# The last output norms of layer 1 on ScalarE, a dummy maximum one batch later, and norm chains without gaps in the drain

**Profiler page.** One profiled execution on the slowest core, in us unless ns is written; L12 is line 12 of the kernel. 1 busy time (PEld: TensorE's weight loads), 2 busy tenths in 40 slices (PEclk: granted clock), 3 DMA queues, 4 the chain that ended last, 5 costly groups with the idle time before them and its releaser, 6 DMA issues.

```text
span 494.6 us, 9502 instructions
## 1 busy us (share of the span) xinstructions
PE 372.1 (75%) x3025; PEld 239.3 (48%) x3025; DVE 377.6 (76%) x1212; ACT 256.6 (52%) x518; POOL 160.3 (32%) x352
## 2 busy tenths in 40 slices
PE   0238899999998547999904789999999861992547
PEld 0112466666665344988901236666665430430247
DVE  7699999999983454574445999999999453799882
ACT  1110477776778217333401057777777841589950
POOL 0832244445643267400055143454531111000000
PEclk9999999999999858999965569999999995996959
DMA  8156333233312012136223211221220000000002
GB/s 222 46 145 238 110 103 99 76 104 89 103 56 63 0 49 71 52 125 226 58 74 86 64 44 52 68 72 36 65 68 4 3 2 0 0 1 0 0 2 85
DMA packets 54175, 34.14 MB, mean 69 GB/s; under 512 B 4950, under 2 KB 51030, under 8 KB 54126
## 3 DMA queue, kind: packets, MB, share of 16 engines
q1 hardware_dynamic: 48862, 29.47, 20.3%
q10 hardware_dynamic: 4240, 1.97, 1.6%
q0 software_dynamic: 1024, 2.10, 1.4%
HBM read 16.26 MB, written 10.49 MB: 54 GB/s over the span
## 4 chain that ended last, share of the span: by engine, by line
PE 49%; DVE 21%; issue 12%; ACT 6%; DMA 5%; POOL 5%; SPq 2%; ACTq 1%; POOLq 0%; DVEq 0%
PE ps L762 11%; PE ps L729 8%; PE ps L749 7%; DVE mx L647 7%; PE ps L1002 3%; PE ps L993 3%; PE ps L1242 3%; DMA qstack<-mt 3%; PE ps L1226 2%; DVE am L1132 2%; PE ps L799 2%; PE ps L825 1%; PE ps L787 1%; DMA ys_d<-on 1%; DVE kstack L1150 1%
## 5 line engine op out<-in xcount | busy, mean ns | idle before, releaser
L647 DVE TENSOR_REDUCE mx<-ps 128x2 f32<-128x512 f32 x256 | 172.5, 682 | 9.2 <-PE ps L749 8.9
L518 ACT ACTIVATE ex<-ps 128x512 f32<-128x512 f32 x256 | 137.7, 603 | 24.2 <-PE ps L729 22.9
L749 PE MATMUL ps<-kstack,qstack 122*128 122x256 bf16 x512 | 95.4, 301 | 13.4 <-DVE mx L647 8.9
L729 PE MATMUL ps<-qstack,kstack 128*128 128x256 bf16 x512 | 79.9, 277 | 4.8 <-ACT ex L518 3.2
L762 PE MATMUL ps<-ex,vpad 128*32 128x256 f32 x1024 | 68.5, 385 | 0.1
L749 PEld LDWEIGHTS ps<-kstack,qstack 122*128 122x128 bf16 x512 | 45.2, 102 | 46.2 <-DVE mx L647 34.3
L729 PEld LDWEIGHTS ps<-qstack,kstack 128*128 128x128 bf16 x512 | 46.1, 99 | 23.5 <-ACT ex L518 11.9
L762 PEld LDWEIGHTS ps<-ex,vpad 128*32 128x32 f32 x1024 | 26.7, 109 | 24.8 <-issue 11.1
L486 POOL DMA_INDIRECT ctxt<-ys_d,gslot x16 | 15.7, 981 | 49.8 <-DMA ys_d<-on 46.0
L1215 PE MATMUL ps<-c,w3t 128*128 128x512 f32 x48 | 23.5, 648 | 10.4 <-ACT w L1107 10.3
L493 POOL TENSOR_SCALAR xn<-x,nw,nmr 128x128 f32<-128x128 f32 x32 | 14.2, 451 | 50.4 <-DVE nmr L609 43.1
(11 more groups left out here) (191 smaller groups left out, 637.9 us busy)
## 6 DMA issues: line engine op xcount, KB each, us to landing
kstack<-kd SPq DMA_DIRECT2D x32, 192.0 KB, 3.0
qstack<-qparts SPq DMA_DIRECT2D x96, 64.0 KB, 2.6
w<-in_L_ffn_W SPq DMA_DIRECT2D x16, 256.0 KB, 3.0
kd<-c SPq DMA_DIRECT2D x6, 512.0 KB, 2.7
kd<-c SPq DMA_DIRECT2D x6, 384.0 KB, 3.6
ot<-xs_d SPq DMA_DIRECT2D x23, 64.0 KB, 1.8
ys_d<-on SPq DMA_DIRECT2D x23, 64.0 KB, 1.5
ctxt<-in_ctx SPq DMA_DIRECT2D x4, 256.0 KB, 6.3
```

Of the source, the lines that this page charges most:

```text
L518: C.activation(ex[:, n % 4, r, :, :], st_bank[u % 3][:, :].rearrange("p (k q) -> p k q", k=2), ACT.Exp, scale=ISQ).then_inc(sm("exp_done"), 1)
L647: V.reduce_max(mx[:, n % 2, :, r, p], a_bank[u % 3][:, :].rearrange("q (t k) -> q t k", t=2), AX.X).then_inc(sm("red_done"), 1)
L729: last = T.matmul(st_bank[u % 3][:, S * t:S * t + S], kstack[:, b % RING, r, s, P * t:P * t + P], qstack[:, b % RING, s, :], start=(t == 0 ...
L749: last = T.matmul(a_bank[u % 3][:, S * t:S * t + S], qstack[0:MROW, n % RING, p, P * t:P * t + P], kstack[0:MROW, n % RING, r, p, :], star ...
```

**Old kernel.**

| what | us |
|---|---|
| time, median of 3 runs (range) | 496.35 (496.18 to 496.38) |
| profiled execution: time, span | 496.3, 494.6 |
| PE, DVE, ACT, POOL busy | 372.1, 377.6, 256.6, 160.3 |
| chain that ended last: PE, DVE, "issue" | 49%, 21%, 12% of the span |
| chain between 411 and 418 us: the one "issue" piece | 5.16 |
| ScalarE copy of 128x256, of 128x512 | 0.37, 0.59 |
| Sigmoid's table load and its first use on ScalarE, at 403.38 | 1.28, 0.20 |
| VectorE idle before the reduction of batch 6's norm, at 406.53 | 0.29 |
| first xmag operation (L1129) starts | 417.16 |

**Task.**

```
def _layernorm(x, axis=-1, eps=1e-05):
    m = jnp.mean(x, axis=axis, keepdims=True)
    v = jnp.var(x, axis=axis, keepdims=True)
    return (x - m) / jnp.sqrt(v + eps)
...
        x = act_qdq(x)                     # scale = max |x| / 32767, over all of x
        up = act_qdq(x @ lpbq_dequant(w_up).T)
        gate = act_qdq(x @ lpbq_dequant(w_gate).T)
...
    x = x + _L0_xattn_ref(_layernorm(x, axis=-1), ctx_1024, ctx_1024, L0_xattn_w_out, L0_xattn_b_out)
    x = x + _L0_ffn_ref(_layernorm(x, axis=-1), L0_ffn_Wr, L0_ffn_W1, L0_ffn_W2)
    x = x + _L1_xattn_ref(_layernorm(x, axis=-1), ctx_1024, ctx_1024, L1_xattn_W_Q, ...)
    x = x + _L1_ffn_ref(_layernorm(x, axis=-1), L1_ffn_w_gate, L1_ffn_w_up, L1_ffn_w_down)
```

**Patch.** In layer 1 the output norms of batches 6 and 7 are applied by ScalarE at (9, 0) and (10, 0), with a scale and a bias for each partition, and no longer by Pool. The dummy maximum moves from (6, 7) to (7, 7), behind Pool's norm of batch 5. In both layers, from b = 8 on, VectorE issues all 15 steps of a batch's norm chain at (b, 0).

```diff
@@ attention_pool
-                if s == 7 and ok(b - 2):
+                if s == 7 and ok(b - 2) and (L == 0 or b - 2 not in ACT_NORMS):
                     n = b - 2
...
-                if L == 1 and (b, s) == (6, 7):
+                if L == 1 and (b, s) == (7, 7):
                     link(pool, G.partition_all_reduce(col(13), zt[:, 0:1], P, bass.bass_isa.ReduceOp.max), "pool_chain")
...
+        ACT_NORMS = (6, 7)
+
         def attention_act(act, L):
             for b, s in steps:
+                if L == 1 and s == 0 and b - 3 in ACT_NORMS:
+                    n = b - 3
+                    k = (b - 1) % 2
+                    act.wait_ge(*upto("ln_step", L, LN_LEN * (b - 1 - LNB + 1)))
+                    act.wait_ge(*upto("xn2_ready", L, n))
+                    for i in range(2):
+                        t = 2 * n + i
+                        last = C.activation(xn[:, t, :], x[:, t, :], ACT.Identity, scale=nw[:, k, 1, 2 + i:3 + i], bias=nmr[:, k, 2 + i:3 + i])
+                    last.then_inc(sm("xn2_ready"), 1)
...
@@ attention_dve
-                    if ok(b + 4) or ok(b - 2):
+                    if (ok(b + 4) or ok(b - 2)) and b < B:
                         ln_dve(dve, L, b, 2 * s + r)
+                    elif ok(b - 2) and (s, r) == (0, 0):
+                        for u in range(LN_LEN):
+                            ln_dve(dve, L, b, u)
```

**Forecast.** At the drain of both layers, with no matrix work of attention left, one thread of short dependent operations sets the time. Layer 1's minus 6.8 and layer 0's minus 1.9 sum to 8.7 us: 487.7 us, range 485.8 to 489.9.

**Outcome.** Change in run time: -1.4%.

| | before | after |
|---|---|---|
| time, median (range), 6 runs each | 496.37 us (496.18 to 501.2) | 489.19 us (487.59 to 492.02) |
| profiled execution: time, span | 496.3, 494.6 us | 489.97, 488.2 us |
| PE, DVE, ACT, POOL busy | 372.1, 377.6, 256.6, 160.3 us | 371.4, 379.8, 258.1, 158.0 us |

The ratio is 0.9855, with a 95% interval of 0.9817 to 0.9893: 7.2 us gained.

A forecast was written before the change was run, and what follows sets the result against it.

The forecast's parts named there:

- the switch between plain and custom work: Layer 1's drain, Pool: the 5.86 us ahead of the first cross-partition maximum goes off the path, minus 5.1 us.
- the dummy's new place: Layer 1, Pool: dummy after the last plain operation, near 397, so its gap ends near 403, before use; minus 5.1 us.
- Unbroken norm chains at layer 1's end: Layer 1, VectorE: batch 6's five steps run earlier, minus 0.9 us; the wait for batch 6's norm goes, minus 0.3.
- its second part: Layer 1's drain: VectorE's 0.29 us wait for batch 6's norm goes, minus 0.3 us.
- ScalarE's pair: Layer 1's last norms: two ScalarE passes take 0.5 us, against Pool's 0.88 plus 0.14 to start; minus 0.5 us.
- The Sigmoid table load: Layer 1, ScalarE, behind the norms: 1.5 us, against about 2.3 until the first operand needs it, so free.
- Layer 1 in all: Layer 1's drain: switch, unbroken chains, norm wait and ScalarE's norms together, minus 6.8 us.
- Layer 0: Layer 0's drain: Pool keeps its norms, unbroken chains bring batch 7's norm earlier, bounded by batch 6's routing; minus 1.9 us.
- TensorE's clock outside the gap: No term; the forecast named only the lower clock in the gap, 0.50, which could give a little more back.

**Why the prediction was right on the time and wrong on what carries it.**

The main cause of the measured 7.2 us: ScalarE took over the norms of batches 6 and 7, so Pool's last plain operation became batch 5's norm, some 10 us earlier. Pool's switch from such plain work to the cross-partition maximum, here called custom, took 5.79 to 6.06 us wherever nothing else held the maximum back (nine cases in seven traces), and MODIFY_POOL_CONFIG for it stood 0.2 us behind the last plain operation in all eight traces. In the kernel before it began at 410.7 us and put 5.86 us ahead of the first maximum; now it runs while Pool is idle. With ScalarE's norms alone added to the kernel before, it took 491.89 us (ratio 0.9913, 0.9875 to 0.995, of the change's 0.9855), and layer 1's closing stage, from its last value products to its first feed-forward product, shrank by 5.28 of the 6.56 us that the whole change took off it. With the two norms put back on Pool, all else changed, the gain was gone (ratio 1.0031).

- The prediction took 5.1 us for the switch between plain and custom work, off the path. The size was right: from batch 7's norm to the first maximum passed 6.74 us before and 1.70 after, 5.04 fewer.
- It gave this to the dummy's new place behind Pool's last plain operation. This step failed. With the dummy put back in its old place the closing stage took 13.35 us instead of 13.28, and without any dummy 13.37. That the number came out all the same is luck: the norms' move, which was booked at 0.5 us for its own speed, stood in the same change and did the work. The argument overlooked that the instruction that configures Pool for the maximum (MODIFY_POOL_CONFIG) waited for no data: with the dummy put back it ran at 400.6 us, right behind the norm's end at 400.43, and the maximum came at 410.40. A dummy that is followed by plain work pays the way back as well: with the norms on Pool they waited 6.90 us behind it. The gaps ahead of the dummy were 5.79 to 6.06 us in seven traces. The time is paid again at each later switch (5.84 us ahead of the dummy and 5.86 us ahead of the real maximum in the kernel before), and it ran ahead of a call that still waited. What Pool does in it no trace shows.
- Unbroken norm chains at layer 1's end: predicted 0.9 and 0.3 us. Breaking them up again cost 1.23 us in the closing stage. About 0.8 are the batch 6 steps that no longer stand behind the last addition (0.89 us from the addition to the statistics with broken chains, 0.11 without), 0.4 the batch 6 reduction, which moved into a wait. The total was right, its second part was a different operation.
- ScalarE's pair: predicted 0.5 us instead of Pool's 0.88, minus 0.5 with the start. It took 0.88. This term was mis-sized: one such operation takes 0.49 us, and it was scaled by width from a copy of 128x256 at 0.37 us that has neither scale nor bias in memory. A plain copy of 128x128 took 0.27 us in the same trace, so width alone doesn't explain it; no run here separates scale and bias from the rest. Only the shorter start was saved, 0.03 us from the offset's end to the norm against 0.18.
- The Sigmoid table load behind them was free, as predicted: it and its first use ended at 412.24 us, and its first operand was ready at 413.09.
- Layer 1 in all: predicted 6.8 us, the traces show 6.56.
- Layer 0: predicted 1.9 us. From the last addition to the keys (TensorE's first work of layer 1) the traces show 1.3 (13.07 to 13.09 us with broken chains, 11.73 to 11.80 without). The routing of batch 6 did bound batch 7's norm, but counted from the addition Pool began it only 0.9 us earlier (5.49 us against 6.43), and the norm came 1.35 us earlier: VectorE finished all of batch 7's chain (173.8) before it touched the routing values that ScalarE had delivered at 173.0. With this chain broken up again in layer 0 alone, the time was 489.74 us (0.9862, 0.9822 to 0.9901), not to be told from 0.9855; its 1.3 us are seen in traces only.
- The fifteen steps of a chain, which now stand ahead of the heads' normalisation, delayed nothing there: from the last value products to the last addition layer 1 took 5.29 us, against 5.28 before. The switch to the maximum was made anew, 5.96 us ahead of the dummy, but out of the way.
- Not in the sum at all: TensorE's clock outside the gap. With a granted clock of 0.50 for the first experts (0.90, then 0.50 with the dummy back) the way to the last value products took 206.2 to 207.4 us, with 1.00 it took 204.1 to 205.2. The profiled execution after the change lost 2.31 us so. The same happened with both layers' chains broken up and with the dummy put back, and not in five other traces, two of them with layer 0's chain unbroken; so the edited lines don't decide it. In the two profiled executions the ends of both layers' attention gave 7.92 us (6.56 and 1.36), yet the spans differ by 6.4: 2.31 us went at the experts and 0.77 in smaller pieces ahead of them, 0.69 of it up to layer 0's last addition, and 1.56 us came back in the last stage. How much of the step from the predicted 8.7 to the median's 7.2 us is clock, no trace can say; the two layer ends alone fell 0.8 us short. What makes the clock fall in one execution and not in the next was only read from traces, not tested: in the three where it was low, the keys' last eight products had run at 1.00 in 3.67 us, against 5.28 to 6.10 us in the others, and TensorE then stood still for 2.7 to 2.8 us. Whether executions of one kernel differ in this, no run here tests.

**What to carry to other kernels.**

An idle gap of 5.8 to 6.1 us on Pool that no data explain, next to a change between plain operations and the custom maximum, was here the switch between the two, and it started behind the last operation of the other kind, not when the waiting one could run. So let another engine take over Pool's last plain operations early. A dummy call added nothing where Pool was idle ahead of the real one anyway, and cost a second switch where plain work followed it. Ask of each part of a change what would be missing without it: here one part carried 5.28 of layer 1's 6.56 us, and one carried nothing.

**What the runs showed of the hardware that had not been expected.**

- The switch cost time in both directions, and not only at the first call: 5.79 to 6.06 us from plain to the maximum (seven traces), 6.73 to 6.93 us from the maximum back to a plain norm (four).
- Its start waited for no data: MODIFY_POOL_CONFIG for the maximum ran at 396.4 us (no dummy), 400.6 (dummy put back) and 400.6 (ScalarE's norms alone), with the maxima at 408.85, 410.40 and 411.68 us, each at once after its input. The way back starts as early: in the kernel before, the configuration for batch 5's norm ran at 392.2 us, at the end of the dummy, while the norm's offset was ready only at 396.21; the norm ran at 399.17.
- An ACTIVATE of 128x128 with scale and bias for each partition took 0.49 us on ScalarE (0.478 to 0.494), more than a copy of twice the columns (0.37 us).
- Where the keys' last eight products ran at a granted clock of 1.00, the experts behind them began at 0.50 or were there after the first microsecond (three traces); where these ran at a mean of 0.59 to 0.69, the experts began at 1.00 (five). The higher clock at the keys brought the first expert forward by 0.5 us at most (12.2 to 12.3 us after the keys' start, against 12.2 to 12.7), and the stage behind it took about 2 us more.
